# Saving a scan's last states by SP-queue DMAs instead of GpSimd copies

### What does this kernel compute?

```python
x_dbl = u @ W_x.T
delta_r, Bm, Cm = jnp.split(x_dbl, [DT_RANK, DT_RANK + D_STATE], axis=-1)
delta = jax.nn.softplus(delta_r @ W_dt.T + b_dt)
A_bar = jnp.exp(delta[..., None] * A)                  # A = -exp(log_A)
b_el = delta[..., None] * Bm[:, :, None, :] * u[..., None]
_, h = jax.lax.associative_scan(combine, (A_bar, b_el), axis=1)   # h = A_bar * h_before + b_el
y = jnp.einsum('bldn,bln->bld', h, Cm)
return y + u * D_param
```

### What was edited?

In even chunks the last column of each half state goes to `state` by a DMA of the SP queue (128 partitions x 2 elements of 4 bytes) at the start of the step, after the half's scans. POOL's copy is gone; its product, and the odd chunk's scan, wait for that DMA, on a semaphore for each state and half. A wait on `wq_ready` is added in front of POOL's rounding.

```diff
-        state_saved = sem("state_saved")
+        state_saved = [[sem(f"state_saved{j}{half}") for half in range(2)] for j in range(NS)]
...
+            def save_state(K, n, half):
+
+                step, cs = K * NS + n, slice(2 * half, 2 * half + 2)
+                sp.wait_ge(scan_done, NC * step + 2 * half + 2)
+                sp.dma_start(state[:, n, cs].unsqueeze(2), h[:, step % NH, cs, L - 1:L]).then_inc(state_saved[n][half], 16)
+
             def body(kind, K, q):
                 for n in range(NS):
+                    if q == 0:
+                        with nc.allow_non_contiguous_dma(reason="the last column of two channel blocks"):
+                            for half in range(2):
+                                save_state(K, n, half)
                     if n == STORE_AT:
...
             def round_up(Q, q, half):
 
                 cs = halves_of[half]
+                pool.wait_ge(wq_ready, 1)
...
                         if q == 0:
-                            g.tensor_copy(state[:, n, cs].unsqueeze(2), hn[:, :, L - 1:L]).then_inc(state_saved, 1)
-                            pool.wait_ge(state_saved, 2 * (K // 2 * NS + n) + half + 1)
+                            pool.wait_ge(state_saved[n][half], 16 * (K // 2 + 1))
...
                         if q == 1 and c % 2 == 0:
-                            dve.wait_ge(state_saved, 2 * (K // 2 * NS + n) + c // 2 + 1)
+                            dve.wait_ge(state_saved[n][c // 2], 16 * (K // 2 + 1))
```

### Where does the old version spend its time?

How to read it: one execution, slowest core, us unless ns; L and a number is a source line. 1 busy time by engine, 2 the same in 40 slices (tenths; PEclk the granted TensorE clock), 3 DMA queues, 4 the chain that set the end, 5 groups by cost and what they waited for, 6 DMA issues and landing times. The chain is left out here.

```text
span 978.2 us, 17421 instructions; the slowest of 8 cores (970.9 to 978.2 us)
## 1 busy us (share of the span) xinstructions
PE 842.6 (86%) x6236; PEld 713.5 (73%) x6236; DVE 901.9 (92%) x942; ACT 908.1 (93%) x1720; POOL 698.0 (71%) x428
## 2 busy tenths in 40 slices
PE   3889988883489988997998899899979988997997
PEld 2778777773368876886787688768857876886786
DVE  2999999999899979999899999999999999998997
ACT  1889999999979998999999999999999999999992
POOL 0003000000489999999999999999999999999997
PEclk8886999997579989999999999999999999998999
DMA  8996899992002113311321231123114212111311
GB/s 243 323 339 228 288 323 339 344 335 85 11 33 89 44 44 98 99 44 51 101 79 44 81 105 46 53 93 93 45 45 126 65 48 88 54 41 48 98 58 61
DMA packets 40730, 118.13 MB, mean 121 GB/s; under 512 B 5091, under 2 KB 5091, under 8 KB 33478
## 3 DMA queue, kind: packets, MB, share of 16 engines
q1 hardware_dynamic: 40646, 117.04, 37.0%
HBM read 108.37 MB, written 8.65 MB: 120 GB/s over the span
## 5 line engine op out<-in xcount | busy, mean ns | idle before, releaser
L471 POOL TENSOR_TENSOR h<-h,crep 128x1024 f32<-128x1024 f32 x256 | 603.2, 2373 | 19.4 <-DVE h L891 8.9
L1095 PE MATMUL BP<-ident,bT 128*128 128x128 f32 x2048 | 327.7, 284 | 58.2 <-DVE h L891 42.4
L539 ACT ACTIVATE bT<-duT,BT 128x512 f32<-128x512 f32 x512 | 360.6, 713 | 8.4 <-PE BP L1095 7.6
L545 ACT ACTIVATE avals<-delta,Aneg 128x512 f32<-128x512 f32 x512 | 358.4, 713 | 0.1
L1095 PEld LDWEIGHTS BP<-ident,bT 128*128 128x128 f32 x2048 | 235.2, 144 | 152.6 <-DVE h L891 79.5
L891 DVE TENSOR_TENSOR_SCAN h<-avals,state,BP 128x512 f32<-128x512 f32 x256 | 309.9, 1262 | 18.2 <-PE BP L1095 14.1
L1053 PE MATMUL Y<-ident,h 128*128 128x128 f32 x2048 | 310.4, 276 | 10.5 <-POOL h L471 10.5
L891 DVE TENSOR_TENSOR_SCAN h<-avals,BP 128x512 f32<-128x512 f32 x256 | 296.8, 1205 | 22.6 <-PE BP L1095 20.7
L1053 PEld LDWEIGHTS Y<-ident,h 128*128 128x128 f32 x2048 | 242.5, 142 | 12.5 <-POOL h L471 12.4
L469 POOL COPY state<-h 128x2 f32<-128x2 f32 x128 | 24.5, 192 | 173.8 <-DVE h L891 172.9
L1032 PEld LDWEIGHTS BP<-xt 128*128 128x128 f32 x426 | 57.4, 206 | 41.4 <-ACT xt L556 40.8
(11 more groups left out here) (167 smaller groups left out, 891.1 us busy)
## 6 DMA issues: line engine op xcount, KB each, us to landing
crep<-c_rows SPq DMA_DIRECT2D x128, 256.0 KB, 3.1
h<-in_L_attn_u SPq DMA_DIRECT2D x27, 1024.0 KB, 9.2
avals<-in_L_attn_u SPq DMA_DIRECT2D x26, 1024.0 KB, 9.6
duT<-in_L_attn_u SPq DMA_DIRECT2D x9, 1024.0 KB, 9.7
xt<-in_L_attn_u SPq DMA_DIRECT2D x8, 1024.0 KB, 7.3
out<-xt SPq DMA_DIRECT2D x7, 1024.0 KB, 5.8
delta<-in_L_ffn_weight SPq DMA_DIRECT2D x1, 1024.0 KB
out<-xt SPq DMA_DIRECT2D x4, 256.0 KB, 2.1
```

The lines of the kernel that those rows point to most:

```text
L471: g.tensor_tensor(hn, hn, crep[:, step % NCREP].unsqueeze(1).to_broadcast([P, NC // 2, L]), ALU.mult).then_inc(prod_done, 1)
L539: ins = a.activation(bT[:, s % NB, i], duT[:, q, i], ACT.Copy, scale=BT[:, q, i, n:n + 1])
L545: a.activation(avals[:, (K * NS + n) % NA, c], delta[:, q, c], ACT.Exp, scale=Aneg[:, c, n:n + 1]).then_inc(a_ready, 1)
L1095: last = t.transpose(BP[unit % NBP][:, j * P:(j + 1) * P], bT[:, buffer, j, c * P:(c + 1) * P], ident[:, :])
```

### How fast was the old version?

| | before |
|---|---|
| time, median of 3 | 983.04 us (980.35 to 983.2) |
| the profiled execution | 980.03 us |
| its span, slowest core | 978.2 us (cores: 970.9 to 978.2) |
| busy: PE, DVE, ACT, POOL | 842.6, 901.9, 908.1, 698.0 us |

### What was expected?

The prediction took ScalarE and POOL as nearly full in the scan chunks, and POOL's wait for late saves as the new limit in even ones. 983 + 208 (four even chunks at +52) = 1191 us; predicted 1190, range 1115 to 1270.

### Did it help?

The edit cost 16.5% of the run time.

With the change the kernel takes 1142.58 us (median; 1141.47 to 1145.61) against 981.69 us of the kernel before: a ratio of 1.1654, 95% interval 1.1632 to 1.1675. It is 161 us slower. The profiled execution has a span of 1140.9 us on its slowest core, core 3.

A forecast was written before the change was run, and what follows sets the result against it.

The forecast's parts named there:

- the place of the saves in the queue: SP queue, even chunks: saves issue only behind a crep load awaiting the previous step's products, so POOL idles; +52 us each.
- The gap: POOL's idle time in each step of an even chunk until a late-issued save has landed: 4.0 us.
- The even chunk before: Length of an even-numbered scan chunk without the change: 88 us, with ScalarE busy 87.95 and POOL 84.53 to 84.54.
- the sum of 208: Time added in the scan by four even chunks, +52 us each: +208 us on top of 983.
- The even chunk after: Length of an even chunk with the change: 16 steps of 8.7 us, each 2 x 2.37 + 4.0, so 140 us.
- Odd chunks would not change: Odd scan chunks save nothing and stay limited by ScalarE and POOL; no time added.
- The copies would give little: Even chunks: POOL loses about 0.2 us in each of 128 halves, some 27 us; little shows, ScalarE being full.
- The way to the other side: Even chunks: POOL's idle time per step stays under 0.7 us, POOL keeps pace with ScalarE; about 978 us; faster 0.02.

### Why was the prediction right, and what its sum had wrong?

The forecast was a slowdown to 1190 us (range 1115 to 1270), by one mechanism: the SP queue works in program order, the crep load (a row of C for a later step) at the end of a step waits for that step's products, and so the next step's saves are issued only when POOL is already idle.

- **The main cause is the place of the saves in the queue, as forecast.** With the same small DMAs issued a step early, ahead of the crep load, the kernel took 982.54 us, 1.002 times the kernel before, instead of 1.165 times; its new semaphores and the added wait on `wq_ready` were the same. With one wait for the products put back in front of them it took 1052.7 us, 1.072 times; with the crep load between that wait and the saves, as in the change, 1142.58.
- **The gap, forecast as 4.0 us a step.** POOL's idle and rounding time between the products of one step and the next was 58.1, 61.6, 61.1 and 64.8 us in the four even chunks, 245.6 / 63 = 3.9 us on average. The size was right, in part by luck, for its parts were not. The forecast had 0.3 us for the crep load's issue, 1.5 for the issue of 256 scattered elements and some 2 for the landing. These elements held the queue for 0.60 us, and the landing, counted from the start of that issue, took 2.9 us behind the crep load, 1.8 with nothing in front. So 45 of the 63 gaps were 3.4 to 3.9 us; the average reached 3.9 by 18 longer ones, up to 5.6, which the forecast did not have.
- **The even chunk before, taken as 88 us: this is the mis-sized term.** The 88 us were the length of the two stretches of the trace that were read, and about the mean of all chunks. By POOL's timeline even chunks took 104.0, 92.3, 92.2 and 92.2 us, 95.2 on average, and odd ones less. That took 4 x 7.2 = 29 us too many into the sum of 208; with 95.2 it gives 1162 us.
- **The even chunk after, forecast as 140 us,** was 539.0 / 4 = 134.8: 4 x 5.2 = 21 us too many. Counted from first product to first product it holds 15 gaps and not 16; the sixteenth falls in the odd chunk before. Both terms together are 50 us, and the forecast lay 47 us above the time.
- **Odd chunks would not change:** 334.2 us before and 335.5 after, right as a sum. But 11.3 us of the latter are the gaps in front of the next even chunk; the rest is 324.2 us, 10 less than before, which the forecast did not have and the runs do not explain.
- **The copies would give little,** since ScalarE has no slack. With no save of any kind the kernel took 972.26 us, 0.85% less than before, though POOL was rid of 24 us of copies. Right.
- **The way to the other side,** a gap under 0.7 us, did not come about in the change. The kernel with the saves issued a step early shows that it was a matter of order, and that even then there was nothing to win: 982.54 us.

The Trainium skill, DMA: Bandwidth & Descriptors, section "Rules for kernel authors", says that a strided last dimension becomes one descriptor per element. The packet counts of the two profiles agree, before and after:

```profile
DMA packets 40730, 118.13 MB, mean 121 GB/s; under 512 B 5091, under 2 KB 5091, under 8 KB 33478
```

```profile
DMA packets 75547, 118.28 MB, mean 104 GB/s; under 512 B 39907, under 2 KB 39907, under 8 KB 68294
```

That is 34816 more small packets for 128 saves, 272 each, 16 more than the 256 elements. The same section advises to issue a DMA early and to wait for it late. The runs agree: with a landing of about 3 us either way, the saves cost 0.2% against the kernel before when they are issued a step early (interval 0.9994 to 1.0047, which includes no change), and 16.5% when they are issued late.

### What carries over to other kernels?

An in-order queue gives every issue the latest of all waits that stand ahead of it: before moving work onto a queue, write down its program order and look for a wait, such as a buffer-reuse wait of a prefetch, that depends on the very work which will wait for the new item. A cheap operation on a busy engine is a bad trade for a DMA round trip if that lies between producer and consumer and the engine has nothing else to do meanwhile: 0.19 us of copy became a gap of 3.9 us a step. Issued early enough to land under other work, the same round trip left the kernel within 0.2% of the one with the copies, and 1.06% above one without any save. And when stages alternate, measure each kind by its own start and end; an average over both mis-sized the sum here by 29 us.

### What did the runs show of the hardware?

- A DMA of 128 x 2 scattered four-byte elements from SBUF to SBUF held the SP queue for 0.60 us. A load of 512 such elements from DRAM, of the vector D at the start of the kernel, held it for 3.1 us, so the cost of an issue does not follow from the number of elements alone.
- Its landing, counted from the start of its issue, took 1.8 us with nothing in front and 2.9 us behind a 256 KB load issued just before it (medians). Behind a 1 MB load of x it took up to 7.7 us in the kernel with the saves a step early, and up to 9.3 with the saves also ahead of that step's x transfers.
- The mean granted TensorE clock was 0.912 on the slowest core after, against 0.948 before, with TensorE waiting more. TensorE was not the limit there: in chunk 2 it was busy for 92.19 of 132.90 us, at a mean granted clock of 0.92.
